# A counting sort's digits swapped between partitions and table columns, its one-hot rows made by paired comparisons

### What does this kernel compute?

```python
edge_index = jnp.stack([src, dst])
# _L0_gnn_ref(x, rbf, ..., ei): row, col = ei
filt = jax.nn.silu(rbf @ Wf1 + bf1) @ Wf2 + bf2
msg = x[col] * filt
agg = jax.ops.segment_sum(msg, row, num_segments=x.shape[0])
h = jax.nn.silu(agg @ Wu1 + bu1) @ Wu2 + bu2
mean = jnp.mean(h, axis=0); var = jnp.mean(jnp.square(h - mean), axis=0)
return x + gamma * (h - mean) * jax.lax.rsqrt(var + BN_EPS) + beta
# _L1_gnn_ref(x, src, dst, ...)
e = jax.nn.relu((x[dst] - x[src]) @ theta_w.T + theta_b + x[src] @ phi_w.T + phi_b)
out = jax.ops.segment_max(e, dst, num_segments=x.shape[0])
return jnp.where(jnp.isfinite(out), out, 0.0)
# the whole
x = _layernorm(x + _L0_gnn_ref(...)); x = _layernorm(x + _L1_gnn_ref(...))
```

### What does the change do?

The digits change places: the low digit (256 values, two halves of 128) lies on the partitions, the high digit (196) along the columns, so that the table is 2 x 196 columns wide. The four one-hot rows of a tile are made by one tensor_tensor comparison, over digits that are written twice side by side (twice). The masks of the earlier edges are compared first, over their whole width, and their four own blocks are then multiplied by the triangular mask in one product. ScalarE instead of VectorE copies the table's high part to bf16. The table of last edges goes to DRAM transposed, in eight DMAs of single elements. 

```diff
@@ -177,29 +177,30 @@
         out_of_order_i = sb("out_of_order_i", [P, 2], I32)
         part_i = sb("part_i", [P, 2, COLS], I32)
         part_f = sb("part_f", [P, NT, 2, SUB])
-        high_b = sb("high_b", [P, COLS], BF16)
+        row_digit_b = sb("row_digit_b", [P, COLS], BF16)
         pay = sb("pay", [P, 2, COLS, W1])
         parts = sb("parts", [P, 2, 2, SUB])
         msg_hot = sb("msg_hot", [P, KC * TE])
         msg = msg_hot[:, :].rearrange("p (c e) -> p c e", c=KC)
-        hot_hi = msg_hot[:, :].bitcast(BF16).rearrange("p (s g k) -> p s g k", s=2, g=SUB)
-        hot_lo = sb("hot_lo", [P, 2, SUB, LO], BF16)
-        high_row = sb("high_row", [P, 2, TE], BF16)
-        hot_hi_t = sb("hot_hi_t", [P, 2, 2, TE], BF16)
+        row_hot = msg_hot[:, :].bitcast(BF16).rearrange("p (s g k) -> p s g k", s=2, g=SUB)
+        col_hot = sb("col_hot", [P, 2, SUB, HI], BF16)
+        twice = sb("twice", [P, 2, 2, SUB, 2], BF16)
+        row_line = sb("row_line", [P, 2, TE], BF16)
+        row_hot_t = sb("row_hot_t", [P, 2, 2, TE], BF16)
         acc_earlier = sb("acc_earlier", [P, 2 * SUB * D])
         acc_d, acc_q = (acc_earlier[:, i * SUB * D:(i + 1) * SUB * D].rearrange("p (g d) -> p g d", g=SUB)
                         for i in range(2))
         earlier = acc_earlier[:, :].bitcast(BF16).rearrange("p (s g e) -> p s g e", s=2, g=SUB)
-        tab_hi = sb("tab_hi", [P, 2, 2 * LO], BF16)
-        tab_lo = sb("tab_lo", [P, 2, 2 * LO], BF16)
-        cnt_s = sb("cnt_s", [P, 2, LO])
-        incl = sb("incl", [P, 2, LO])
+        tab_hi = sb("tab_hi", [P, 2, 2 * HI], BF16)
+        tab_lo = sb("tab_lo", [P, 2, 2 * HI], BF16)
+        cnt_s = sb("cnt_s", [P, 2, HI])
+        incl = sb("incl", [P, 2, HI])
         tot = sb("tot", [P, 2])
         off = sb("off", [P, 2])
-        base = sb("base", [P, 2, LO])
+        base = sb("base", [P, 2, HI])
         place_f = sb("place_f", [P, 2, SUB])
         place_i = sb("place_i", [P, 2, SUB], I32)
-        picked = sb("picked", [P, SUB, LO], BF16)
+        picked = sb("picked", [P, SUB, HI], BF16)
         pay_t = sb("pay_t", [P, 2, SUB, W0])
 
 
...
@@ -375,8 +376,12 @@
                          pay[:, 1, :, :].rearrange("p t w -> p (t w)")).then_inc(s_in_order, 16)
 
             sp.wait_ge(s_vector, 5)
-            sp.dma_start(last_edges.rearrange("(c p k) -> p c k", p=P, k=LO), cnt_s[:, :, :]).then_inc(s_last, 16)
-            sp.wait_ge(s_last, 16)
+            for c in range(2):
+                to = last_edges.rearrange("(k c p) -> c p k", p=P, c=2)[c]
+                for q in range(4):
+                    sp.dma_start(to[:, q * HI // 4:(q + 1) * HI // 4], cnt_s[:, c, q * HI // 4:(q + 1) * HI // 4],
+                                 allow_slow_non_contiguous=True).then_inc(s_last, 16)
+            sp.wait_ge(s_last, 16 * 8)
             sp.wait_ge(s_const, 11)
             sp.dma_start(last_edge[:, 0:NN * R],
                          last_edges[0:NN * P * R].rearrange("(p j) -> p j", p=P)).then_inc(s_last, 16)
...
@@ -589,8 +594,8 @@
             def add_counts(s, last_sem):
                 for g in range(SUB):
                     for c in range(2):
-                        mm = pe.matmul(tab_bank[0:min(P, HI - c * P), c * LO:(c + 1) * LO], hot_hi[:, s, g, c * P:min((c + 1) * P, HI)],
-                                       hot_lo[:, s, g, :], start=False, stop=(g == SUB - 1 and c == 1),
+                        mm = pe.matmul(tab_bank[:, c * HI:(c + 1) * HI], row_hot[:, s, g, c * P:(c + 1) * P],
+                                       col_hot[:, s, g, :], start=False, stop=(g == SUB - 1 and c == 1),
                                        skip_group_check=True)
                 mm.then_inc(last_sem, 1)
 
...
@@ -660,13 +665,13 @@
                     for g in range(SUB):
                         if g % 2 == 0:
                             wait(pe, so["place_found"], 2 * (t.n - 1) + g // 2 + 1)
-                        to = place_bank[g // 2][:, (g % 2) * LO:(g % 2 + 1) * LO]
+                        to = place_bank[g // 2][:, (g % 2) * HI:(g % 2 + 1) * HI]
                         for c in range(2):
-                            hot = hot_hi_t[:, s, c, g * P:(g + 1) * P]
-                            pe.matmul(to, hot, tab_hi[:, s, c * LO:(c + 1) * LO], start=(c == 0), stop=False)
-                            pe.matmul(to, hot, tab_lo[:, s, c * LO:(c + 1) * LO], start=False, stop=False)
+                            hot = row_hot_t[:, s, c, g * P:(g + 1) * P]
+                            pe.matmul(to, hot, tab_hi[:, s, c * HI:(c + 1) * HI], start=(c == 0), stop=False)
+                            pe.matmul(to, hot, tab_lo[:, s, c * HI:(c + 1) * HI], start=False, stop=False)
                         for e in range(g + 1):
-                            mm = pe.matmul(to, earlier[:, s, e, g * P:(g + 1) * P], hot_lo[:, s, e, :],
+                            mm = pe.matmul(to, earlier[:, s, SUB - 1 - e, g * P:(g + 1) * P], col_hot[:, s, e, :],
                                            start=False, stop=(e == g))
                         if g % 2:
                             mm.then_inc(so["looked_up"], 1)
...
@@ -863,6 +868,15 @@
                         act.activation(h1[:, s, o, :], h1_bank[o][:, :], ACT.Silu,
                                        bias=cols[:, 0, o:o + 1]).then_inc(so["h1"], 1)
 
+                def table_high(t):
+                    s = t.slot(2)
+                    if t.k is None and t.c == 0:
+                        act.wait_ge(so["base_in"], 1)
+                    else:
+                        act.wait_ge(so["added"], t.n)
+                    wait(act, so["looked_up"], 2 * (t.n - 1))
+                    act.copy(tab_hi[:, s, :], tab_bank[:, 0:2 * HI]).then_inc(so["tab_hi_ready"], 1)
+
                 def lay_out(t):
                     s = t.slot(2)
                     wait(act, so["scattered"][s], 64 * t.turn(2))
...
@@ -997,51 +1011,62 @@
 
             def split(a, so):
 
-                dve.tensor_scalar(part_i[:, 0, :], key_i[:, a, :], 8, None, ALU.logical_shift_right)
-                dve.tensor_scalar(part_i[:, 1, :], key_i[:, a, :], LO - 1, None, ALU.bitwise_and).then_inc(so["split"], 1)
+                dve.tensor_scalar(part_i[:, 0, :], key_i[:, a, :], LO - 1, None, ALU.bitwise_and)
+                dve.tensor_scalar(part_i[:, 1, :], key_i[:, a, :], 8, None, ALU.logical_shift_right).then_inc(so["split"], 1)
                 dve.wait_ge(so["split"], 1)
                 dve.tensor_copy(part_f[:, :, 0, :], halves(0))
-                dve.tensor_copy(high_b[:, :], part_i[:, 0, :])
+                dve.tensor_copy(row_digit_b[:, :], part_i[:, 0, :])
                 dve.tensor_copy(part_f[:, :, 1, :], halves(1)).then_inc(so["split"], 1)
                 dve.wait_ge(so["split"], 2)
 
-            def tile_parts(so, parts_sem, used):
+            def tile_parts(so, placing, used):
 
                 def body(t):
                     wait(dve, so[used], t.n - 1)
-                    dve.tensor_copy(parts[:, t.slot(2), :, :], part_f[:, bass.ds(t.n, 1), :, :].rearrange(
-                        "p a c s -> p (a c) s")).then_inc(so[parts_sem], 1)
+                    at = part_f[:, bass.ds(t.n, 1), :, :].rearrange("p a c s -> p (a c) s")
+                    if placing:
+                        dve.tensor_copy(parts[:, t.slot(2), :, :], at)
+                    dve.tensor_copy(twice[:, t.slot(2), :, :, :].rearrange("p c s b -> p (c s) b"),
+                                    at.rearrange("p c (s b) -> p (c s) b", b=1).to_broadcast([P, 2 * SUB, 2])).then_inc(
+                                        so["parts"], 1)
                 return body
 
-            def high_hots(t, so, parts_sem):
-                s = t.slot(2)
-                dve.wait_ge(so[parts_sem], t.n + 1)
-                for g in range(SUB):
-                    dve.tensor_scalar(hot_hi[:, s, g, 0:HI], iota_b[:, 0:HI], parts[:, s, 0, g:g + 1], None, ALU.is_equal)
-
-            def low_hots(t, so, hot_sem):
-                s = t.slot(2)
-                for g in range(SUB):
-                    mm = dve.tensor_scalar(hot_lo[:, s, g, :], iota_b[:, :], parts[:, s, 1, g:g + 1], None, ALU.is_equal)
-                mm.then_inc(so[hot_sem], 1)
+            def numbers(n):
+
+                return iota_b[:, 0:n].rearrange("p (a k b) -> p a k b", a=1, b=2).to_broadcast([P, SUB, n // 2, 2])
+
+            def digits(s, digit, n):
+
+                return twice[:, s, digit, :, :].rearrange("p g (a b) -> p g a b", a=1).to_broadcast([P, SUB, n // 2, 2])
+
+            def row_hots(t, so, placing):
+                s = t.slot(2)
+                dve.wait_ge(so["parts"], NT * placing + t.n + 1)
+                dve.tensor_tensor(row_hot[:, s, :, :].rearrange("p g (k b) -> p g k b", b=2),
+                                  numbers(LO), digits(s, 0, LO), ALU.is_equal)
+
+            def col_hots(t, so, hot_sem):
+                s = t.slot(2)
```

(81 more changed lines are left out.)

### What did one profiled run look like?

How to read it: one execution, slowest core, us unless ns; L and a number is a source line. 1 busy time by engine, 2 the same in 40 slices (tenths; PEclk the granted TensorE clock), 3 DMA queues, 4 the chain that set the end, 5 groups by cost and what they waited for, 6 DMA issues and landing times.

```text
span 2353.3 us, 35305 instructions
## 1 busy us (share of the span) xinstructions
PE 1910.2 (81%) x8271; PEld 1203.0 (51%) x8271; DVE 1669.1 (71%) x5642; ACT 1013.0 (43%) x2163; POOL 1477.2 (63%) x1703
## 2 busy tenths in 40 slices
PE   3699999996999999777777777747877787787775
PEld 2488888874666666432333333315445544445542
DVE  5999999995999998777777777744444444444443
ACT  0033332222344444356767676654444444444442
POOL 2057777775444444376776767647777777777773
PEclk9999999997999999989999999978887888988887
DMA  2011111116666667269999999962333333333331
GB/s 51 31 54 63 68 67 62 63 71 180 174 181 188 178 178 227 78 219 310 311 317 320 312 316 315 307 201 81 79 85 90 93 96 97 97 98 98 99 99 48
DMA packets 242131, 353.21 MB, mean 150 GB/s; under 512 B 109307, under 2 KB 167475, under 8 KB 241962
## 3 DMA queue, kind: packets, MB, share of 16 engines
q0 software_dynamic: 65856, 141.45, 19.5%
q10 hardware_dynamic: 54004, 128.11, 14.8%
q1 hardware_dynamic: 122230, 83.20, 13.6%
HBM read 210.72 MB, written 180.54 MB: 166 GB/s over the span
## 4 chain that ended last, share of the span: by engine, by line
DVE 27%; issue 19%; DMA 18%; POOL 17%; PE 11%; ACT 3%; ACTq 1%; SPq 1%; DVEq 1%; POOLq 1%
POOL gathered_all L504 7%; DMA layer_all<-d_sorted,node_i 6%; DMA out_dram<-node_x_all 5%; DMA gathered_all<-in_x_dram,ends_i 4%; POOL out_dram L513 4%; POOL layer_all L541 3%; DVE msg_hot L1020 3%; POOL node_x_all L504 3%; DVE hot_lo L1025 3%; PE bank L812 3%; DVE picked L1105 3%; PE bank L814 3%; DVE pay_t L1120 2%; DVE layer_all L1206 2%; DMA node_x_all<-x_tab,ends_i 2%
## 5 line engine op out<-in xcount | busy, mean ns | idle before, releaser
L541 POOL DMA_INDIRECT layer_all<-d_sorted,node_i x392 | 391.2, 998 | 162.7 <-issue 112.8
L504 POOL DMA_INDIRECT gathered_all<-in_x_dram,ends_i x196 | 202.6, 1033 | 222.0 <-DVE ends_i L1142 170.0
L775 PE MATMUL bank<-layer_all,ident 128*128 128x512 f32 x392 | 213.1, 670 | 121.2 <-DVE layer_all L1281 121.2
L1366 DVE TENSOR_TENSOR_SCAN layer_all<-same_row,layer_all,bank 128x512 f32<-128x512 f32 x96 | 122.8, 1280 | 211.3 <-PE bank L814 211.3
L931 ACT ACTIVATE node_x_all<-bank,neg,inv 128x256 f32<-128x256 f32 x392 | 224.4, 573 | 94.5 <-DVE neg L1312 92.2
L496 POOL DMA_INDIRECT sorted<-pay_t,place_i x196 | 193.1, 985 | 88.8 <-issue 82.5
L513 POOL DMA_INDIRECT out_dram<-layer_all,tail_i x196 | 195.6, 998 | 78.9 <-issue 57.3
L504 POOL DMA_INDIRECT gathered_all<-x_tab,ends_i x196 | 188.5, 962 | 88.6 <-issue 59.4
L933 ACT ACTIVATE layer_all<-bank,neg,inv 128x256 f32<-128x256 f32 x392 | 225.7, 576 | 0.0
L504 POOL DMA_INDIRECT node_x_all<-x_tab,ends_i x196 | 185.2, 945 | 59.7 <-issue 58.2
L1281 DVE SCALAR_TENSOR_TENSOR layer_all<-layer_all,node_i,bank 128x256 f32<-128x256 f32 x392 | 161.9, 474 | 84.8 <-DMA layer_all<-d_sorted,node_i 84.5
(11 more groups left out here) (186 smaller groups left out, 3961.9 us busy)
## 6 DMA issues: line engine op xcount, KB each, us to landing
node_x_all<-in_x_dram SPq DMA_DIRECT2D x97, 512.0 KB, 5.6
x_tab<-layer_all ACTq DMA_DIRECT2D x97, 512.0 KB, 3.6
out_dram<-node_x_all ACTq DMA_DIRECT2D x97, 512.0 KB, 5.2
edge<-sorted SPq DMA_DIRECT2D x49, 520.0 KB, 4.2
d_sorted<-layer_all ACTq DMA_DIRECT2D x49, 512.0 KB, 3.1
layer_all<-d_sorted,node_i POOLq DMA_INDIRECT x392
sorted<-pay_t,place_i POOLq DMA_INDIRECT x196, 2.5
gathered_all<-in_x_dram,ends_i POOLq DMA_INDIRECT x196
```

The costliest lines, as they stand in the source:

```text
L504: pool.indirect_dma_start(out=to[:, g, :], out_offset=None, in_=table, in_offset=bass.IndirectOffsetOnAxis(ap=idx[g], axis=0)).then_inc(do ...
L541: pool.indirect_dma_start(out=node_d[0:rows, s, j, :], out_offset=None, in_=d_sorted, in_offset=bass.IndirectOffsetOnAxis(ap=node_i[0:rows ...
L775: pe.matmul(z[i], ident[0:rows, 0:rows], node_d[0:rows, s, 2 * i:2 * i + 2, :].rearrange("p a d -> p (a d)"), start=False, stop=True).then ...
```

### How fast was the old version?

| what | value |
|---|---|
| time, median of 3 | 2356.32 us |
| time of the profiled execution; its span | 2355.09 us; 2353.3 us |
| busy of the span: PE, VectorE (DVE), ScalarE (ACT), GpSimd (POOL) | 1910.2, 1669.1, 1013.0, 1477.2 us |
| 30 to 112 us, counting (82 us): PE, DVE, ACT, POOL busy | 54.00, 80.70, 0.69, 6.80 us |
| 122 to 514 us, placing (392 us): PE, DVE, ACT, POOL busy | 389.50, 386.71, 120.75, 276.74 us |
| granted clock of TensorE in these two stretches | 0.96, 1.00 of full speed |
| DMA share in these two stretches | 0.13, 0.18 |

### Faster or slower?

Change in run time: +5.2%.

The changed kernel takes 2479.88 us (median of 4; 2464.75 to 2484.49) against 2355.68 us for the kernel before in the same comparison: a ratio of 1.0515, 95% interval 1.0468 to 1.0562. It is 124 us slower, where 33 us faster was forecast. All of the loss lies in the sort: the last payload scatter of the placing pass starts at 659.0 us instead of 529.6.

What follows compares the result with a forecast made beforehand. VectorE was taken to bound the counting pass and GpSimd, left alone, to hold the placing pass. Counting 24 + placing 8 + prefix work 1 = 33 us saved, giving 2323 us, range 2288 to 2356.

Steps and rivals of the forecast that it cites:

- unseen: Store of the last-edges table: its 50176 pieces of 4 bytes have 390 us to land, priced at nothing.
- the 4-byte pieces delay the scatters: Placing pass, part of the strongest way to slower, with placing gaining nothing: 2380 us; slower overall given 0.13.
- a slower counting pass: Same slower case: the paired comparison runs at the f32 rate, counting costs 0.4 us a tile more, 20 us.
- 24 us were forecast: Counting pass, bound by VectorE: fewer, wider comparisons take it from 1.7 to 1.2 us a tile, over 49 tiles.
- The 1 us forecast for the narrower prefix work: Prefix work between counting and placing: working on 392 columns saves 1 us.
- a gain of 8: Placing pass: freed VectorE and TensorE time mostly becomes waiting on GpSimd, so only 8 us are saved.
- 0.1 us a tile for less contention: Placing pass: small allowance a tile within the 8 us gain, GpSimd otherwise returning after 8.12 us.
- 3 us in the drain: End of the placing pass: allowance of 3 us within the 8 us gain.
- about 2 were forecast: Placing pass: VectorE loses about 2 us a tile of table copying, masks, one-hots and picking.

### Why was the prediction wrong?

The change was forecast to save 33 us and cost 124.

**The main cause, which the forecast took for free: the table of last edges leaves in 50176 pieces of 4 bytes.** The forecast counted the pieces, saw that there were about 390 us until anyone needs the table, and priced them at nothing. They did land in time: after 232 us. The step that failed is that the pieces would land "unseen": the forecast asked only who waits for this transfer, not who shares the DMA engines with it. While the pieces drain, the DMA share is 1.40 instead of 0.17, the payload scatters of the placing pass land after 19.4 us instead of 2.5, and since the payload buffer has two slots, VectorE and ScalarE stand still until a scatter has landed, for 112 and 151 of the 231 us of this stretch. In 225 us the changed kernel issues 45 scatters where the kernel before issues 104. With the store alone made in one DMA of long runs, the changed kernel takes 2361.9 us instead of 2479.9; with the pieces alone put into the kernel before, that one goes from 2356.5 to 2451.0 us. Both directions name the same cause: 118 of 124 us. The two prices differ as the drains do: 232 us and 15 tiles fewer in the stretch with the new compute, 204 us and 12 tiles fewer without it, at 8.1 to 8.3 us a tile.

The Trainium skill says on the page "DMA: Bandwidth & Descriptors", section "Queues, rings and completion order", that each DMA engine takes turns between the queues that have work for it, a packet at a time. The trace agrees as far as it shows: scatters do land during the drain, but eight times later. No run separates this turn-taking from other ways in which small writes could slow the scatters.

The forecast did name "the 4-byte pieces delay the scatters" among the ways to a slower time, with 2380 us as the end. The mechanism was right, but of the 24 us between that end and the kernel before, 20 were for a slower counting pass, so about 4 were left for the pieces, which cost 118. The profile of the kernel before had no DMA of this form, and the forecast put no time per piece on it. Here it is 74 ns a piece and engine, 65 in the kernel before with the pieces (204 us).

**The counting pass: the size was right, the gain did not arrive.** 24 us were forecast, and the pass ended 22.8 us earlier. (In its steady part a tile took 1.58 us and now takes 1.16; the forecast had read 1.7 and estimated 1.2.) The failed step is that this would move the start of the placing pass by as much. TensorE's next product waits for the filter weights, which are queued behind the attribute load, and that ends near 110 us. Before, counting ended at 113.7 us and hid this; after, TensorE waited 18.5 us. Its first product of the prefix sum moved from 117.5 to 111.2 us, so about 6 us of 23 survived. With three quarters of the attribute load left out 17.9 us came back. This was readable ahead: GpSimd's first attribute step in the kernel before starts at 110.37 us. The 1 us forecast for the narrower prefix work was of the right size: from the copy of the counts to the first one-hot row of the placing pass it took 7.2 us in the kernel before and 6.3 in the run with the small attribute load.

**The placing pass: a loss of about 10 us instead of a gain of 8.** The forecast said that GpSimd, untouched by the change, would hold the pass at 8.1 us a tile, and it allowed 0.1 us a tile for less contention and 3 us in the drain. The step that failed is that GpSimd's own work would not grow. VectorE did get lighter, by 1.5 us a tile where about 2 were forecast (from 8.0 to 6.5 us busy), and this bought nothing. In the changed kernel with the one-piece store VectorE and TensorE do wait, and GpSimd comes back after 8.44 us:

```profile
301.51 1.01 POOL L497 DMA_INDIRECT sorted<-pay_t,place_i  x1 [0.69 <-DVE pay_t L1134]
...
305.36 1.25 POOL L497 DMA_INDIRECT sorted<-pay_t,place_i  x1 [0.30 <-issue]
...
307.00 0.53 POOL L476 CAST attr_c<-attr_left 128x240 bf16<-128x240 f32 x1
...
309.95 1.01 POOL L497 DMA_INDIRECT sorted<-pay_t,place_i  x1 [0.62 <-DVE pay_t L1134]
```

Its fourth scatter takes 1.25 us instead of 0.96, and its first cast 0.53 us instead of 0.39. Over 200 to 500 us the means are these (busy us, mean ns; the scatter and the first cast), first in the kernel before, then in the changed one with the one-piece store, whose scatter takes 1023 ns on average:

```profile
L496 POOL DMA_INDIRECT sorted<-pay_t,place_i x145 | 142.8, 985 | 58.1 <-issue 56.0 <-PE bank L629 2.1
L475 POOL CAST attr_c<-attr_left 128x240 bf16<-128x240 f32 x36 | 14.1, 393 | 4.8
```

```profile
L476 POOL CAST attr_c<-attr_left 128x240 bf16<-128x240 f32 x35 | 17.3, 495 | 4.7
```

Four scatters and that cast are 0.25 us a tile longer. From the first scatter to the last it is 403 us instead of 393, so the 8 us of gain that were forecast became a loss of about 10. Taking 1.9 us a tile of GpSimd's work away brought 23 us, so it was the pace-maker of the changed kernel, with the next limit at 7.9 us a tile. Giving the table's cast back to VectorE brought 6.9 us. On ScalarE the cast stands behind the copies of the tile before, and VectorE waits 1.6 us a tile for a result that it could make in 0.56. But that wait only moved to another place in VectorE's tile; what did get shorter is GpSimd's work (with the cast on VectorE, 200 to 500 us):

```profile
L497 POOL DMA_INDIRECT sorted<-pay_t,place_i x144 | 145.5, 1010 | 58.3 <-issue 34.8 <-DVE pay_t L1131 23.5
L476 POOL CAST attr_c<-attr_left 128x240 bf16<-128x240 f32 x36 | 13.9, 387 | 4.8
```

Making the one-hot rows by single comparisons again brought nothing (2.4 us slower; first cast 0.40 us, but scatter 1.06), so the paired comparison alone is not what holds GpSimd up.

What stays open: what stretches GpSimd's fourth scatter and first cast (it changes with the order of VectorE's work, and no run shows by which instruction); and whether GpSimd alone held the pass in the kernel before, since its work was lightened only in the changed one. In the kernel before TensorE and VectorE were busy nearly all the time too, while GpSimd's instructions filled 277 of 392 us, the rest being gaps for which the profile names no wait.

The sum of the two smaller parts: the first scatter starts 4 us earlier (132.1 instead of 136.4 us) and placing takes 10 us longer, which leaves the kernel with the one-piece store about 6 us over the kernel before; 5.5 were measured (2361.9 against 2356.5 us).

### What carries over to other kernels?

A transfer that nobody waits for still uses the engines that others wait for: before calling a DMA hidden, count its pieces, price one from a trace, and look at which short transfers run beside it and how many buffers stand behind them. When the layout of a table is turned, see to the store of that table, and keep its runs long. And a stage made faster gains only down to the next thing that ends late: look for a load or a queue that ended just before the stage did.

### What did the runs show of the hardware?

- 50176 stores of 4 bytes from SBUF to DRAM in eight DMAs took 232 us: 74 ns for each on an engine, 0.9 GB/s in all. Beside them a scatter of 128 rows of 1 KB landed after 19.4 us instead of 2.5.
- The attribute load of 1944.7 KB on 127 partitions is issued at 30.2 us, and the first step on its data is at 109.9 us: 25 GB/s. From 92 to 109 us, with little beside it, the DMA share is 0.06 and the rate 26 GB/s. The Trainium skill, page "DMA: Bandwidth & Descriptors", section "Why a DMA increments its semaphore by 16 and not by 1", says that the number of engines has to divide the slowest dimension, so that 127 partitions go to one engine. The share agrees with that (one of 16 engines is 0.0625). With 32 partitions and a quarter of the data, 490 KB issued at 30.0 us had landed by 38 us: 60 GB/s or more, over twice the 26 GB/s of the full load; no run loaded all of the data on a number of partitions that 16 divides.
- A bf16 comparison of two tiles over 1024 elements, the one-hot digits repeated in pairs, took 710 ns, and one over 784 elements 559 ns: 0.63 ns an element between the two (151 / 240), against 1.03 ns (528 / 512) between the tensor_tensor rows of 512 and 1024 elements with f32 inputs in the kernel before, of which the shorter reads PSUM and writes bf16.
